# A selective scan in chunks of 512 steps: TensorE sums states two units behind in place of three

## The chip, the core and the metric

The kernel runs on one core of one Trainium2 chip. The metric is the device time of one execution, in microseconds (us). The core's engines run side by side and wait for each other on semaphores: TensorE (PE, with PEld for its weight loads), VectorE (DVE), ScalarE (ACT) and GpSimd (POOL). SyncE (SP) issues all DMAs.

## The reference, cut to what matters

```python
proj = x @ x_proj_w.T + x_proj_b                 # x: (4, 2048, 256)
dt_r, Bm, C = jnp.split(proj, [64, 64 + 16], axis=-1)
dt = softplus(dt_r @ dt_proj_w.T + dt_proj_b)
dA = exp(einsum('bld,dn->bldn', dt, -exp(A_log)))
dBX = (dt * x)[..., None] * Bm[:, :, None, :]
# scan along l:  h[l] = dA[l] * h[l-1] + dBX[l]
y = einsum('bldn,bln->bld', h, C)
x = layernorm(x + y)
x = layernorm(x + einsum('bsd,od->bso', x, ternary(weight) * alpha) + bias)
```

## The kernel before, in words

The 8192 rows are cut into 16 chunks of 512 steps. A chunk has 16 units of work: 2 groups of 8 of the 16 states, times 2 halves of 128 of the 256 features (together four "streams"), times 4 pieces of 128 steps. So there are 256 units. A unit goes through four engines:

1. TensorE, `fill` (L851, 16 matmuls): forms the unit's inputs in one of two PSUM tiles `dbx`.
2. VectorE: `add_past` (L663) adds what the stream's piece before left over, and `scan` (L678) runs the recurrence over 128x1024 elements into one of four SBUF tiles `states`.
3. GpSimd: `take_past` (L361 or L366) forms the leftover for the stream's next piece, then L393 multiplies the states by C in place.
4. TensorE, `sum_states` (L879, 8 transposing matmuls): adds the eight states into the bank `y[h]` of the unit's half.

Every engine walks the same list of slots, 16 to a chunk, written out by hand; one slot holds one unit. The table `SLOT` gives the order: streams 0 and 2 take the even slots and 1 and 3 the odd ones, and the last two pieces of stream 3 fall into slots 1 and 3 of the next chunk. "Slot 14" below means the unit of slot 14.

In slot n TensorE issues the fill of unit n+1, then the work of "place 0", then the sum of unit n-LAG, then the work of "place 1". The two places hold the projection and preparation of the next chunk (`prep`: L890, L917, L901, L909, L926, L934) and the layer norms and feed-forward of the chunk before (`post`: L977, and L988 with L990). The waits that matter here:

```python
# fill(n), TensorE          pe.wait_ge(S["scan_ok"], n - 1)     scan n-2 has read this dbx tile
# sum_states(n), TensorE    pe.wait_ge(S["prod_ok"], n + 1)     product n is done
# scan(n), VectorE          dve.wait_ge(S["y_ok"], n - 3)       sum n-4 has read this states tile
```

When both groups of states of a half are summed, ScalarE's `copy_y` (L543) copies the bank `y[h]` to `xs`: y[0] whole after the sum of slot 14, y[1] in two halves, after the sums of slot 15 and of the late slot 3. `start_y` (L864) then opens the bank for the next chunk, and waits for these copies (`y_sum`). The sum of the late unit in slot 1 waits for the first copy of y[1] too. ScalarE walks the slots as well: per slot two of the `decay` exponentials (L416), and `prep` and `post` steps among them, such as `proj` (L502) at the end of slot 0.

The inputs of `fill`, `u_stack`, go through DRAM: ScalarE makes them in two halves, SyncE writes each with one DMA (L242) and reads it back with eight (L251), all in SyncE's own order. The second half is first needed by the fill that stands in slot 3 of the next chunk.

Of the kernel before, what the change touches and what calls it, by code (L numbers as in the profile page):

```python
# [56 lines left out]
EXP_LN_SET = 6  # L57
SCRATCH = 256
EARLY = 1
LAG = 3  # L60


SLOT = {0: (0, 0), 2: (0, 1), 4: (0, 2), 6: (0, 3), 5: (1, 0), 7: (1, 1), 9: (1, 2), 11: (1, 3),
# [61 lines left out]
def walk(ch, s, d):  # L125

    n = unit(ch, s) + d
    return (Chunk(PLACES[n][0]), PLACES[n][1]) if 0 <= n < len(PLACES) else None


def selective_scan_ternary_kernel(nc, x, x_t, xproj_t, xproj_b, dtw_t, dt_b, a_log, ffn_t, alpha, ffn_b,
                                  u_scr, b_scr, c_scr, out):
    with ExitStack() as ctx:  # L133
# [272 lines left out]
        def _(act):  # L406
# [130 lines left out]
            def copy_y(c, h, ts, last):  # L537

                part = xs[c.par][:, ts, h * P:(h + 1) * P]
                if c.off >= 2:  # L540
                    act.wait_ge(S["stored"], c.times(32, -32))
                act.wait_ge(S["y_ok"], unit(c, last) + 1)
                nc.scalar.activation(part, y[h][:, ts, :], ACT.Copy).then_inc(y_sum[h], 1)  # L543

            def rstd_of(c, k, q):

                m, ts = 2 * k + q, slice(q * QT, (q + 1) * QT)
                act.wait_ge(S["mv_ok"], c.times(2 * LT, (m + 1) * QT))
                if c.off or k:
                    act.wait_ge(S["shift_ok"], c.times(4, m - 1))  # L550
                nc.scalar.activation(rstd[:, ts], moments[:, ts, 1], ACT.Ln, bias=eps_col[:]).then_inc(S["lnv_ok"], 1)  # L551
                act.wait_ge(S["lnv_ok"], c.times(4, m + 1))
                nc.scalar.activation(rstd[:, ts], rstd[:, ts], ACT.Exp, scale=-0.5).then_inc(S["rstd_ok"], 1)

            def normalise(c, q):
                act.wait_ge(S["shift_ok"], c.times(4, q + 1))
                for t in range(q * QT, (q + 1) * QT):
                    nc.scalar.activation(xs[c.par][:, t, :], xs[c.par][:, t, :], ACT.Identity,  # L558
                                         bias=shift[:, t:t + 1], scale=rstd[:, t:t + 1]).then_inc(S["xn_ok"], 1)

            def normalise_out(c, q):
                act.wait_ge(S["shift_ok"], c.times(4, 2 + q + 1))
                for t in range(QT):
                    tt = q * QT + t
                    nc.scalar.activation(xs[c.par][:, tt, :], misc[q][:, t * D:(t + 1) * D], ACT.Identity,  # L565
                                         bias=shift[:, tt:tt + 1], scale=rstd[:, tt:tt + 1]).then_inc(S["out_ok"], 1)

            def xn_transposed(c, q):
                act.wait_ge(S["xnt_ps"], c.times(2, q + 1))
                if c.off or q:  # L570
                    act.wait_ge(S["ffn_ps"], c.times(LT, q * QT))
                act.wait_ge(S["dt_ok"], preps(c) * 2)
                nc.scalar.activation(xnt[:], misc[q][:, :].rearrange("p (h l) -> p h l", h=H),  # L573
                                     ACT.Copy).then_inc(S["xnt_ok"], 1)
# [3 lines left out]
                return min(c.off + 3, NCH)  # L578

            def post(c, s, place):  # L580
                if (s, place) == (2, 0):
                    copy_y(c, 0, slice(0, LT), LAST_SLOT[2])
                if (s, place) == (3, 0):
                    copy_y(c, 1, slice(0, QT), UPC - 1)
                if (s, place) == (7, 0):
                    copy_y(c, 1, slice(QT, LT), LAST_SLOT[3])
                if (s, place) == (5, 1):
                    rstd_of(c, 0, 0)
                if (s, place) == (7, 0):
                    normalise(c, 0)  # L590
                if (s, place) == (9, 0):
                    xn_transposed(c, 0)
                if (s, place) == (9, 1):
                    rstd_of(c, 0, 1)
                if (s, place) == (10, 1):
                    normalise(c, 1)
                if (s, place) == (12, 1):
                    xn_transposed(c, 1)
                    rstd_of(c, 1, 0)
                if (s, place) == (13, 1):  # L600
                    normalise_out(c, 0)
                if (s, place) == (15, 1):
                    rstd_of(c, 1, 1)
                if (s, place) == (16, 1):
                    normalise_out(c, 1)

            def slot(i, s):
                k = s % 4
                for place in range(2):
                    for late in range(2):  # L610
                        if (i + (-1 - late)).exists():
                            post(i + (-1 - late), s + late * UPC, place)
                    for early in range(2):
                        if (i + (1 + early)).exists():
                            prep(i + (1 + early), s - early * UPC, place)
                    if place == 0 and s < 12 and i.exists():
                        decays(i, 1 + s // 4, k)
                    if place == 0 and s >= 12 and (i + 1).exists():
                        decays(i + 1, 0, k)
# [215 lines left out]
        def _(pe):  # L835
            def fill(i, s):

                c, g, ls = at(i, s)
                n, r = unit(i, s), ring(i, s, 2)
                h, ng = g % H, g // H  # L840
                if g == 0 and ls in (0, NLS // 2):
                    pe.wait_ge(u_in[ls // (NLS // 2)], c.times(16 * PAIRS, 16 * PAIRS))
                if g == 0 and ls == 0:
                    pe.wait_ge(S["b_in"], c.times(16 * BL, 16 * BL))
                if not isinstance(n, int) or n >= 2:
                    pe.wait_ge(S["scan_ok"], n - 1)
                for k in range(LS // BL):
                    blk = ls * (LS // BL) + k
                    for b in range(G // GB):
                        n0 = ng * G + b * GB  # L850
                        last = nc.tensor.matmul(dbx[r][:, b, :, k * BL:(k + 1) * BL].rearrange("p g l -> p l g"),  # L851
                                                u_stack[c.par][:, blk, h * P:(h + 1) * P],
                                                b_diag[c.par][:, blk, :, n0:n0 + GB],
                                                start=(k == 0), stop=(k == LS // BL - 1), skip_group_check=True)
                last.then_inc(S["dbx_ok"], 1)
# [13 lines left out]
            def sum_states(i, s):  # L869

                c, g, ls = at(i, s)
                h, ng = g % H, g // H
                if ng == 0 and ls == 0:
                    start_y(c, h)
                pe.wait_ge(S["prod_ok"], unit(i, s) + 1)
                if g == STREAMS - 1 and ls == NLS // 2:
                    pe.wait_ge(y_sum[h], c.times(2, 1))
                for n in range(G):
                    last = nc.tensor.matmul(y[h][:, ls, :], states[ring(i, s, 4)][:, n, :], ident[:], is_transpose=True,  # L879
                                            start=False, stop=(ng == NG - 1 and n == G - 1), skip_group_check=True)  # L880
                last.then_inc(S["y_ok"], 1)
# [126 lines left out]
            def slot(i, s):  # L1008
                for place in range(2):
                    if at(i, s) is not None:  # L1010
                        nxt = walk(i, s, 1)
                        if place == 0 and nxt is not None:
                            fill(*nxt)
                        old = walk(i, s, -LAG)
                        if place == 1 and old is not None:
                            sum_states(*old)
                    for late in range(2):
                        if (i + (-1 - late)).exists():
                            post(i + (-1 - late), s + late * UPC, place)
                    for early in range(2):  # L1020
                        if (i + (1 + early)).exists():
                            prep(i + (1 + early), s - early * UPC, place)
# [18 lines left out]
            for s in range(4):  # L1041
                slot(end, s)
            for d in range(LAG - 1, -1, -1):
                sum_states(*walk(end, 3, -d))
# [30 lines left out]
```

## Time and profile before

| | |
|---|---|
| median of 3 runs | 870.59 us (870.29 to 874.12) |
| profiled execution: its time, its span | 871.66 us, 869.9 us |
| busy: DVE, PE, POOL, ACT, PEld | 745.2, 713.0, 669.5, 612.5, 611.8 us |
| one chunk in the steady part, from the scan of slot 2 at 503.58 to the next at 553.32 | 49.74 us |
| mean granted TensorE clock | 0.953 of full |

The profile is of one execution, 1.07 us above the median of the runs; 1.8 us of its time lie outside the span. The first scan starts at 49.11 us and the last ends at 848.51 us, so 799 us hold the 256 units.

### The profile page before, as it was taken

Reading aid. Unit: us, or ns where it says so; the run is one execution under the profiler, and the core shown is the slowest. Engines: PE = TensorE matmul, PEld = TensorE weight load, DVE = VectorE, ACT = ScalarE, POOL = GpSimd, SP = SyncE. Lnnn points to the kernel's source line nnn. Section 1 sums busy time; section 2 is a strip of 40 time slices with the busy share of each in tenths; the row PEclk is TensorE's granted clock in tenths of the full one; section 3 lists DMA queues with packets and bytes.
Section 4 is the critical chain, followed back from the end, with each engine's and each line's share of the span. In section 5 each row is a group of like instructions: output and inputs, shape, how many; then the busy total and the mean of one; then the engine's idle time right before and its main releaser. Section 6 shows DMA issues by size and latency. Waiting matters only on the chain.

```text
span 869.9 us, 19794 instructions
## 1 busy us (share of the span) xinstructions
PE 713.0 (82%) x7202; PEld 611.8 (70%) x7202; DVE 745.2 (86%) x968; ACT 612.5 (70%) x1204; POOL 669.5 (77%) x570
## 2 busy tenths in 40 slices
PE   2358889798888979888897979889798988888875
PEld 1147778687777868777786868777687877777763
DVE  6138999998989899999989999998998999899982
ACT  2537677867778786877867687787778777786633
POOL 0027988787888878888887888888787888888971
PEclk8558999999999999999999999999999999999996
DMA  2696959596876949698794968879495877969200
GB/s 70 115 201 150 194 144 170 159 203 161 172 187 146 219 106 196 154 200 171 154 214 97 184 173 187 176 139 221 120 185 146 187 175 143 216 129 197 67 25 25
DMA packets 189061, 136.49 MB, mean 157 GB/s; under 512 B 85218, under 2 KB 168484, under 8 KB 188964
## 3 DMA queue, kind: packets, MB, share of 16 engines
q1 hardware_dynamic: 188964, 135.23, 71.8%
q8 instruction: 57, 0.93, 0.5%
q14 instruction: 40, 0.33, 0.1%
HBM read 111.59 MB, written 23.59 MB: 155 GB/s over the span
## 4 chain that ended last, share of the span: by engine, by line
POOL 73%; issue 21%; DVE 2%; PE 1%; POOLq 1%; ACT 1%; ACTq 0%; DVEq 0%
POOL states L393 66%; POOL past L361 5%; POOL a_first L376 1%; POOL carry L366 1%; PE misc L990 1%; POOLq L392 0%; DVE b_diag L785 0%; DVE b_diag L784 0%; POOLq L360 0%; POOLq L133 0%; PE y L879 0%; PE misc L977 0%; ACT e_t L573 0%; PE misc L988 0%; PE misc L917 0%
## 5 line engine op out<-in xcount | busy, mean ns | idle before, releaser
L678 DVE TENSOR_TENSOR_SCAN states<-decay,dbx 128x1024 f32<-128x1024 f32 x256 | 584.1, 2282 | 83.4 <-PE y L879 50.0
L393 POOL TENSOR_TENSOR states<-states,c_all 128x1024 f32<-128x1024 f32 x256 | 605.0, 2363 | 24.1 <-DVE states L678 5.3
L851 PE MATMUL dbx<-b_diag,u_stack 128*128 128x64 bf16 x4096 | 276.1, 248 | 68.5 <-DVE states L678 50.0
L416 ACT ACTIVATE decay<-dtt,a_neg 128x508 f32<-128x508 f32 x512 | 332.1, 710 | 0.0
L851 PEld LDWEIGHTS dbx<-b_diag,u_stack 128*128 128x128 bf16 x4096 | 245.4, 123 | 100.8 <-DVE states L678 63.7
L879 PE MATMUL y<-ident,states 128*128 128x128 f32 x2048 | 274.0, 278 | 4.5 <-POOL states L393 4.5
L879 PEld LDWEIGHTS y<-ident,states 128*128 128x128 f32 x2048 | 239.0, 144 | 29.8 <-issue 15.7
L361 POOL TENSOR_TENSOR past<-a_first,states 128x8 f32<-128x8 f32 x192 | 41.6, 216 | 110.3 <-DVE states L678 108.1
L551 ACT ACTIVATE rstd<-moments,eps_col 128x2 f32<-128x2 f32 x64 | 18.8, 294 | 81.2 <-DVE moments L745 81.1
L990 PE MATMUL misc<-w_ffn,e_t 128*128 128x256 f32 x256 | 73.9, 412 | 0.0
L917 PE MATMUL misc<-proj,dtw 65*128 65x256 f32 x128 | 38.8, 428 | 29.9 <-ACT b_parts L488 18.3
L461 ACT ACTIVATE u_parts<-misc 128x512 bf16<-128x512 f32 x32 | 19.1, 596 | 47.6 <-PE misc L926 47.6
L990 PEld LDWEIGHTS misc<-w_ffn,e_t 128*128 128x128 f32 x256 | 44.3, 193 | 11.5 <-issue 0.4
L917 PEld LDWEIGHTS misc<-proj,dtw 65*128 65x128 f32 x128 | 22.9, 199 | 39.0 <-issue 20.7
L565 ACT ACTIVATE xs<-misc,shift,rstd 128x256 f32<-128x256 f32 x64 | 32.7, 561 | 20.0 <-DVE shift L756 20.0
L926 PE MATMUL misc<-ident,ut 128*128 128x128 f32 x128 | 23.8, 315 | 18.8 <-DVE ut L711 18.8
L890 PE MATMUL misc<-xt,w_proj 128*112 128x512 f32 x64 | 37.5, 673 | 0.0
L558 ACT ACTIVATE xs<-xs,shift,rstd 128x256 f32<-128x256 f32 x64 | 34.9, 594 | 3.1 <-DVE shift L756 1.6
L663 DVE TENSOR_TENSOR dbx<-dbx,past 128x8 f32<-128x8 f32 x192 | 29.9, 156 | 8.0 <-PE dbx L851 7.0
L934 PE MATMUL misc<-u_parts,neg_ident 128*128 128x512 bf16 x64 | 25.3, 395 | 12.3 <-ACT u_parts L465 10.6
L376 POOL TENSOR_TENSOR a_first<-a_neg,dtt 128x32 f32<-128x32 f32 x64 | 14.8, 253 | 26.6 <-ACT dtt L453 26.6
L926 PEld LDWEIGHTS misc<-ident,ut 128*128 128x128 f32 x128 | 16.4, 159 | 25.8 <-DVE ut L711 25.2
(70 smaller groups left out, 567.3 us busy)
## 6 DMA issues: line engine op xcount, KB each, us to landing
c_all<-c_scr SPq DMA_DIRECT2D x128, 512.0 KB, 6.4
u_stack<-u_scr SPq DMA_DIRECT2D x256, 128.0 KB, 6.4
u_scr<-u_parts SPq DMA_DIRECT2D x32, 384.0 KB, 5.4
xt<-in_x_t SPq DMA_DIRECT2D x16, 512.0 KB, 5.7
out_y<-xs SPq DMA_DIRECT2D x32, 256.0 KB, 6.4
b_diag<-b_scr SPq DMA_DIRECT2D x256, 8.0 KB
b_scr<-b_parts SPq DMA_DIRECT2D x16, 128.0 KB, 2.0
c_scr<-proj SPq DMA_DIRECT2D x16, 32.0 KB, 5.4
```

The source lines that it names most:

```text
L361: nc.gpsimd.tensor_tensor(past[:, ring(i, s + 2, 2), :], a_first[c.par][:, h, ng * G:(ng + 1) * G, ls + 1], end, ALU.mult).then_inc(S["pas ...
L393: nc.gpsimd.tensor_tensor(h[:], h[:], c_all[:, g // H, ls], ALU.mult).then_inc(S["prod_ok"], 1)
L416: nc.scalar.activation(decay[g][:, :, j, 1:LS], dtt[c.par][:, h, :].rearrange("p (s l) -> p s l", l=LS)[:, :, 1:LS], ACT.Exp, scale=a_neg[ ...
L558: nc.scalar.activation(xs[c.par][:, t, :], xs[c.par][:, t, :], ACT.Identity, bias=shift[:, t:t + 1], scale=rstd[:, t:t + 1]).then_inc(S["x ...
L565: nc.scalar.activation(xs[c.par][:, tt, :], misc[q][:, t * D:(t + 1) * D], ACT.Identity, bias=shift[:, tt:tt + 1], scale=rstd[:, tt:tt + 1 ...
L678: nc.vector.tensor_tensor_scan(out=states[r][:].rearrange("p g l -> p (g l)"), data0=decay[g][:, ls].rearrange("p g l -> p (g l)"), data1= ...
L851: last = nc.tensor.matmul(dbx[r][:, b, :, k * BL:(k + 1) * BL].rearrange("p g l -> p l g"), u_stack[c.par][:, blk, h * P:(h + 1) * P], b_d ...
L879: last = nc.tensor.matmul(y[h][:, ls, :], states[ring(i, s, 4)][:, n, :], ident[:], is_transpose=True, start=False, stop=(ng == NG - 1 and ...
L890: last = nc.tensor.matmul(misc[0][0:PROJ, :], w_proj[:, h, :], xt[c.par][:, h, :], start=(h == 0), stop=(h == H - 1))
L917: last = nc.tensor.matmul(misc[q][:, h * QL:(h + 1) * QL], dtw[0:RANK + 1, h * P:(h + 1) * P], proj[0:RANK + 1, q * QL:(q + 1) * QL], star ...
L926: last = nc.tensor.matmul(misc[q][:, at_d:at_d + P], ut[:, h, t * P:(t + 1) * P], ident[:], is_transpose=True, start=(t == 0 and h == 0), ...
L990: last = nc.tensor.matmul(o, xnt[:, h, t * P:(t + 1) * P], w_ffn[:, h, :], start=False, stop=(h == H - 1))
```

## The change

The constant `LAG` goes from 3 to 2: in slot n TensorE sums unit n-2, not n-3. Two of the three copies out of the y banks stand one slot earlier in ScalarE's list. The copy of the first half of y[1] stays where it was. `start_y` moves with the sum it belongs to. Nothing else differs; the lists of VectorE, GpSimd and SyncE are the same.

```diff
-LAG = 3
+LAG = 2
...
             def post(c, s, place):
-                if (s, place) == (2, 0):
+                if (s, place) == (1, 0):
                     copy_y(c, 0, slice(0, LT), LAST_SLOT[2])
                 if (s, place) == (3, 0):
                     copy_y(c, 1, slice(0, QT), UPC - 1)
-                if (s, place) == (7, 0):
+                if (s, place) == (6, 0):
                     copy_y(c, 1, slice(QT, LT), LAST_SLOT[3])
```

On TensorE, from slot 0 to slot 2 of a chunk, the order before was this (`dbx` with a number is a fill, `states` with a number is the tile that a sum reads; slot 2 scans into states0, slot 3 into states1):

```order
L851 MATMUL dbx1<-b_diag1,u_stack1 128x16x4 x16
L890 MATMUL misc0<-xt1,w_proj 112x512
L879 MATMUL y1<-ident,states3 128x128 x8
L851 MATMUL dbx0<-b_diag0,u_stack0 128x16x4 x16
L917 MATMUL misc0<-proj,dtw 128x256 x2
L879 MATMUL y0<-ident,states0 128x128 x8
L851 MATMUL dbx1<-b_diag1,u_stack1 128x16x4 x16
L901 MATMUL misc1<-ident,proj 128x112 x4
L879 MATMUL y1<-ident,states1 128x128 x8
L909 MATMUL misc1<-b_parts,neg_ident 128x4x16
```

And now, at the same place:

```order
L851 MATMUL dbx1<-b_diag1,u_stack1 128x16x4 x16
L890 MATMUL misc0<-xt1,w_proj 112x512
L879 MATMUL y0<-ident,states0 128x128 x8
L851 MATMUL dbx0<-b_diag0,u_stack0 128x16x4 x16
L917 MATMUL misc0<-proj,dtw 128x256 x2
L879 MATMUL y1<-ident,states1 128x128 x8
L851 MATMUL dbx1<-b_diag1,u_stack1 128x16x4 x16
L901 MATMUL misc1<-ident,proj 128x112 x4
L864 MATMUL y0<-ident,xt0 128x128 x4
L879 MATMUL y0<-ident,states2 128x128 x8
L909 MATMUL misc1<-b_parts,neg_ident 128x4x16
```

The sum that reads states0 stood behind the fill of slot 2 (dbx0) and L917; now it stands ahead of both. The opening of y[0] (L864) came one slot later before.

On ScalarE, from slot 0 to slot 2 of the same chunk, the copy out of y[0] (L543 with `128x4x128`) stood here before:

```order
L565 ACTIVATE xs0<-misc1,shift,rstd 128x256 x2
L502 ACTIVATE proj<-misc0,proj_bias 112x512
L416 ACTIVATE decay1<-dtt0,a_neg 128x4x127 x2
L433 ACTIVATE e_t<-misc0 128x512
L435 ACTIVATE e_t<-e_t 128x512
L543 ACTIVATE xs1<-y0 128x4x128
L441 ACTIVATE w_t<-e_t 128x512
L478 ACTIVATE b_parts<-misc1 128x4x3x16
```

Now:

```order
L565 ACTIVATE xs0<-misc1,shift,rstd 128x256 x2
L502 ACTIVATE proj<-misc0,proj_bias 112x512
L543 ACTIVATE xs1<-y0 128x4x128
L416 ACTIVATE decay1<-dtt0,a_neg 128x4x127 x2
L433 ACTIVATE e_t<-misc0 128x512
L435 ACTIVATE e_t<-e_t 128x512
L441 ACTIVATE w_t<-e_t 128x512
L478 ACTIVATE b_parts<-misc1 128x4x3x16
```

The copy has moved ahead of one pair of decays and of the two steps on `e_t`.

## Rows read from the trace of the kernel before

**Rows 1.** The page, part 4: the chain that ended last, by engine.

```profile
POOL 73%; issue 21%; DVE 2%; PE 1%; POOLq 1%; ACT 1%; ACTq 0%; DVEq 0%
```

**Rows 2.** Waits, whole run: who waited for whom, total us, times, longest.

```profile
DVE states L678 <- PE y L879: 50.0, 71, 1.7
...
PE dbx L851 <- DMA u_stack<-u_scr: 18.5, 4, 12.2
...
DVE states L678 <- ACT decay L416: 11.8, 29, 0.6
PE misc L917 <- ACT proj L502: 11.6, 15, 1.8
```

**Rows 3.** Groups of VectorE in one chunk, 503.58 to 553.32: busy, mean ns | idle before.

```profile
L678 DVE TENSOR_TENSOR_SCAN states<-decay,dbx 128x1024 f32<-128x1024 f32 x16 | 36.5, 2282 | 3.9 <-PE y L879 3.0 <-ACT decay L416 0.9
```

**Rows 4.** Timeline of VectorE, slots 11, 15, 1 to 3: start, us, instruction, idle before.

```profile
532.27 2.29 DVE L678 TENSOR_TENSOR_SCAN states<-decay,dbx 128x1024 f32<-128x1024 f32 x1 [0.73 <-PE y L879]
...
544.25 2.29 DVE L678 TENSOR_TENSOR_SCAN states<-decay,dbx 128x1024 f32<-128x1024 f32 x1 [0.35 <-ACT decay L416]
...
551.79 0.15 DVE L663 TENSOR_TENSOR dbx<-dbx,past 128x8 f32<-128x8 f32 x1
553.32 2.29 DVE L678 TENSOR_TENSOR_SCAN states<-decay,dbx 128x1024 f32<-128x1024 f32 x1 [1.38 <-PE y L879]
...
556.18 2.28 DVE L678 TENSOR_TENSOR_SCAN states<-decay,dbx 128x1024 f32<-128x1024 f32 x1
```

**Rows 5.** Timeline of TensorE's matmuls, slots 11, 12, 14, 15, 1, 2 and 3.

```profile
532.19 1.06 PE L851 MATMUL dbx<-b_diag,u_stack 128*128 128x64 bf16 x16
...
535.23 1.06 PE L851 MATMUL dbx<-b_diag,u_stack 128*128 128x64 bf16 x16
...
536.56 1.04 PE L879 MATMUL y<-ident,states 128*128 128x128 f32 x8
...
543.08 1.04 PE L879 MATMUL y<-ident,states 128*128 128x128 f32 x8
543.96 1.06 PE L851 MATMUL dbx<-b_diag,u_stack 128*128 128x64 bf16 x16
544.82 1.09 PE L890 MATMUL misc<-xt,w_proj 128*112 128x512 f32 x2
545.75 1.04 PE L879 MATMUL y<-ident,states 128*128 128x128 f32 x8
...
549.42 1.07 PE L851 MATMUL dbx<-b_diag,u_stack 128*128 128x64 bf16 x16
551.18 1.13 PE L917 MATMUL misc<-proj,dtw 65*128 65x256 f32 x4 [0.69 <-ACT proj L502]
552.15 1.04 PE L879 MATMUL y<-ident,states 128*128 128x128 f32 x8
553.02 1.06 PE L851 MATMUL dbx<-b_diag,u_stack 128*128 128x64 bf16 x16
...
555.76 1.05 PE L851 MATMUL dbx<-b_diag,u_stack 128*128 128x64 bf16 x16 [0.38 <-DVE states L678]
```

**Rows 6.** Timeline of GpSimd (the product of slot 15) and ScalarE, same chunk.

```profile
546.91 2.36 POOL L393 TENSOR_TENSOR states<-states,c_all 128x1024 f32<-128x1024 f32 x1
...
550.44 0.69 ACT L502 ACTIVATE proj<-misc,proj_bias 112x512 f32<-112x512 f32 x1
...
556.90 0.37 ACT L543 ACTIVATE xs<-y 128x256 f32<-128x256 f32 x1
```

**Rows 7.** Slots 10 to 2: length, busy us by engine, clock, DMA share, GB/s.

```profile
529.12:553.32 24.20, 23.24 (x231) 19.66 (x229) 20.74 (x28) 17.60 (x35) 21.40 (x17) 1.00 1.04 178
```

**Rows 8.** SyncE's issues of u_stack's second half and of the save before.

```profile
523.63 0.48 SPq L242 DMA_DIRECT2D u_scr<-u_parts  x1
...
542.51 3.88 SPq L251 DMA_DIRECT2D u_stack<-u_scr  x8
```

**Rows 9.** The page, part 6: issues, KB each, median us from issue to landing.

```profile
u_stack<-u_scr SPq DMA_DIRECT2D x256, 128.0 KB, 6.4
```

## The prediction, made before the changed kernel ran

> **What bounds the kernel now.** I read the chain that ended last first. It gives GpSimd 73% and "issue" 21% [rows 1]. That chain names GpSimd because every product is followed by the next scan's wait, but the 21% are GpSimd waiting with nothing of its own to do. So I looked next at who waits for whom. VectorE, which runs the scans, waits 50.0 us in 71 waits for sums on TensorE, and 11.8 us in 29 waits for decays on ScalarE [rows 2]. In one chunk of 49.74 us the scans stand idle 3.9 us, 3.0 of it for sums [rows 3].
>
> The decay waits are of two kinds. The one in slot 15 is in truth a wait for a sum: the scan starts at 544.25 [rows 4], and the sum that frees its states tile runs from 543.08 for 1.04 us, to 544.12 [rows 5]. That is 0.13 us before the scan, as for the other scans that a sum releases: in slot 2 the sum ends at 553.19 [rows 5] and the scan starts at 553.32 [rows 4]. So 0.35 us per chunk of the "decay" waits belong to sums, and the removable wait is 3.0 + 0.35 = 3.35 us per chunk, 6.7% of it.
>
> Why a sum is late is seen in slot 2. The scan needs the fill of its own slot and the sum of the unit four back. On TensorE the fill starts at 549.42 and is done after 1.07; then L917 waits 0.69 us for `proj`, runs, and only then comes the sum at 552.15 [rows 5]. The scan's own input had been ready since 551.94, when `add_past` (551.79, 0.15) was done. It waited 1.38 us for the sum alone [rows 4]. In slots 11, 12 and 14 the feed-forward stands in L917's place.
>
> **The change part by part.** With LAG 2 the sum that scan n needs stands ahead of fill n, not behind it. The scan needs the fill anyway, so the wait for a sum as such goes: gain 3.35 us per chunk. No instruction is added or removed.
>
> What comes instead is TensorE's own pace. A fill, the place 0 work and a sum still have to run in each slot, and fill n now has to wait for all of it. I walk the new order from the fill of slot 12, which starts at 532.19 right behind other TensorE work and stays there. Prices are distances between starts where TensorE does not idle [rows 5]: a slot with feed-forward, fill to fill, 3.04 (532.19 to 535.23); slot 12's fill and transposes to its sum 1.33 (535.23 to 536.56); a sum 0.87 (552.15 to 553.02); a fill 0.86 (543.96 to 544.82); a projection half 0.93 (544.82 to 545.75); L917 0.97 (551.18 to 552.15). Slots 11, 13 and 14 take 3.04 each, slot 12 takes 1.33 + 0.87 = 2.20, slots 15 and 0 take 0.86 + 0.93 + 0.87 = 2.66 each, slot 1 takes 0.86 + 0.97 + 0.87 = 2.70. The sum is 19.34, so the fill of slot 3 starts at 551.53 in place of 553.02 and ends 1.06 later, at 552.59. TensorE gains only 1.49 us here: what it did not idle before it cannot save.
>
> VectorE, with 3.35 us of waits gone, would start the scan of slot 2 at 553.32 - 3.35 = 549.97 and that of slot 3 at 556.18 - 3.35 = 552.83 [rows 4]. But slot 3's `add_past` needs the fill, so it comes at about 552.7. About 0.6 us of VectorE work lie there (slot 2's scan ended at 553.32 + 2.29 = 555.61, slot 3's started at 556.18 [rows 4]). The scan starts at about 553.3: 0.5 us are lost again. In slots 3 to 8 VectorE has more steps of its own and TensorE fewer, so TensorE catches up. Net: 3.35 - 0.5 = 2.85 us per chunk.
>
> L917's wait for `proj`, 11.6 us in 15 waits [rows 2], goes in the walk: `proj` ended at 551.13 [rows 6] and follows a VectorE step of slot 0, 1.97 us earlier now (3.35 less slot 2's 1.38), so it is there by 549.2, while TensorE reaches L917 at 551.53 - 0.87 - 0.97 = 549.7. If it stayed, 11.6 us would come back; below, it costs nothing. I take nothing, and keep 11.6 for the range.
>
> The copies: the one of y[0] moves with its sum, ahead of two decays, and delays the steps on `e_t` by its own length; they lead to VectorE work of slot 2, which by the walk waits for the fill anyway. The copy of the first half of y[1] is not moved, while the sum that waits for it is. It starts at 556.90 and takes 0.37 [rows 6]; the new place of that sum is right behind the fill at 555.76 [rows 5], at 556.62, so TensorE waits about 0.65 us there. Behind it stand slot 4's fill and L917, where TensorE has time. I take 0, with 0.65 as the other bound.
>
> The DMAs: from slot 10 to slot 2 the 16 DMA engines are busy at a share of 1.04 [rows 7]. The second half of `u_stack` is issued from 542.51 to 546.39 [rows 8] and lands, with the median of 6.4 [rows 9], at about 552.8 (an estimate); the fill that needs it starts at 555.76 [rows 5]. That fill moves forward by at most the 1.49 of the fill ahead of it, so a reserve of 3.0 becomes 1.5. The chain that feeds it starts with the save at 523.63 [rows 8], ahead of the stretch that shrinks, and gains nothing from it. TensorE has waited for `u_stack` four times already [rows 2]. Bounds: 0 if the reserve holds, 1.49 us in each chunk if it is gone. Since it is half gone and the waits are few, I take a fifth of the upper bound, 0.3 per chunk.
>
> The sum: of 16 chunks the first and the last lack parts of the pattern, so I count 14.5 (14.5 x 3.35 = 48.6 us, of the 50.0 + 14.5 x 0.35 = 55 us of waits for sums in the whole run; the rest stays uncounted). 14.5 x (2.85 - 0.3) = 37 us. The profiled execution took 871.66 us, so 834.7; it lay 1.07 above the median, so the median should come out at 833.6. I say 833.5 us, 4.3% faster.
>
> TensorE's row is where I chose between two readings. Its matmuls are busy 23.24 of 24.20 us, its weight loads 19.66 [rows 7]. The Trainium skill (Perfetto Trace Analysis, section Identifying the Most-Contended Engine) says that matmul busy time is no good measure of TensorE's headroom and weight-load busy time is. By that rule of the Trainium skill, TensorE could shrink to 19.66, below VectorE's 20.74, no loss of 0.5 would arise, and the time would be 822. The distances between starts decide against it here, since they hold no overlap.
>
> **The rivals.**
> *TensorE is not in the way* (the fill of slot 3 is in time, the DMAs too): the whole 3.35 x 14.5 = 48.6 us, 822 us. For it: slots 3 to 8 leave slack that can carry over. Against: the walk. The rule of the Trainium skill above (Perfetto Trace Analysis) leads here.
>
> *Fills bind earlier or the DMAs do*: `proj` stays late (11.6), or `u_stack` arrives late by up to 1.49 x 14.5 = 21.6 in place of my 4.4. Time 845 to 851, both 862. For it: the DMA share of 1.04. Against: DMA time is free in slots 3 to 8.
>
> *The product gates TensorE, and it gets slower.* A sum now follows its product by one slot less, and behind a waiting sum stands a fill. Take slot 15: its product ended at 546.91 + 2.36 = 549.27 [rows 6], by now 1.97 earlier, 547.3; its sum stands at 551.53 - 0.87 = 550.7. The reserve is 3.4 us here. If every sum waited, three slots would take scan 2.29, product 2.36 with 0.37 ahead of it (544.25 + 2.29 to 546.91 [rows 4, 6]), sum 0.87, fill 1.06 and about 0.6 of VectorE: 7.6 us, against 3 x 49.74 / 16 = 9.3 now. It decides only if TensorE's other work and its waits inside that loop pass 1.7 us, which slots with L917 and the wait on the unmoved copy could reach. Two such slots a chunk, each 2 us late beyond the gain of 2.85, would make 871.7 + 14.5 x (4 - 2.85) - 1.1 = 887.
>
> *Nothing changes*: the sums' waits turn into waits for fills one for one. Against: fill n has nothing new ahead of it but a sum that was there before.
>
> **How the numbers follow.** My forecast, 828 to 843: 0.55. TensorE not in the way, 817 to 828: 0.15. Fills or DMAs bind, 843 to 866: 0.16. No change within 0.5%, which is about what a measurement of this kernel can tell: 0.06. Slower: 0.08. Faster is 0.55 + 0.15 + 0.16 = 0.86. The range of 8 in 10 runs from 817, where all waits go with a margin for sums outside the pattern, to 855, where one of the two bounds above has come true.
>
> **What would show it.** In the profile after, VectorE's wait for L879 should be nearly gone; a wait of `add_past` (L663) for L851 of about 0.5 us per chunk should appear, in slot 3; a chunk should take about 47.2 us; L917's wait for `proj` should shrink; the decay wait in slot 8 should stay, that in slot 15 go. The prediction fails if L851 waits for `u_stack` in most chunks, or if L879 waits for products.

## The result, and the profile after

| | before | after |
|---|---|---|
| median | 870.44 us (868.74 to 874.12, 4 runs) | 839.76 us (839.46 to 843.21, 4 runs) |
| ratio of the times, 95% interval | | 0.9631 [0.9608, 0.9654] |
| profiled execution: time, span | 871.66 us, 869.9 us | 839.77 us, 838.0 us |
| a chunk in the steady part, scan of slot 2 to scan of slot 2 (median of 15) | 49.77 us | 47.46 us |
| slot 8 to the next slot 2 (median of 15; sum) | 30.20; 447.0 us | 27.86; 416.1 us |
| slot 2 to slot 8 (median; sum of the same 15 chunks) | 19.57; 303.5 us | 19.59; 302.4 us |

The change takes 3.7% off. The prediction was 833.5 us, 4.3% off, in a range of 817 to 855. Between the two profiled executions 31.9 us went, where 37 were predicted. All of it comes out of one stretch of the chunk, slot 8 to slot 2, with 30.9 us. Slot 2 to slot 8 gave 1.1 us, and that is a balance of other things: four such stretches of before were 0.7 to 1.1 us longer than the rest, 3.6 us together, and in the one shown below the mean granted clock was 0.92, full speed (2.4 GHz) with a piece at 1.2 GHz, in place of 1.00. After has none of these, its first stretch is 0.8 shorter, and five others are longer by 2.9 us together (the part on the DMA term below). The way to the first slot 2 became 1.4 us longer and the tail 1.3 us shorter. The first scan came at 49.1 to 51.0 us in all the profiles of this study and by no rule of lag or order, so I count that to the spread between runs.

The length of one stretch, busy time of TensorE, its weight loads, VectorE, ScalarE and GpSimd, clock, share of the DMA engines and GB/s, before, chunk 4 from slot 2 to slot 8:

```profile
203.38:223.71 20.33, 16.01 (x168) 14.26 (x166) 18.94 (x25) 16.94 (x36) 14.69 (x13) 0.92 0.45 127
```

The same view after, slot 8 to slot 2 of a chunk in the middle:

```profile
505.44:533.31 27.87, 26.12 (x268) 22.70 (x266) 26.64 (x37) 19.77 (x39) 25.52 (x21) 1.00 0.95 180
```

VectorE (the third busy time, 26.64) now leaves 1.2 us free there. The page after, part 4:

```profile
POOL 73%; issue 22%; DVE 2%; PE 2%; POOLq 1%; ACT 1%; ACTq 0%; DVEq 0%
```

The chain's shares are within a point of those of before [rows 1], though 32 us have gone: this chain runs through GpSimd either way, and where the wait sat cannot be read from it. The waits of after (total us, times, longest) tell it:

```profile
DVE stats L738 <- PE misc L990: 20.6, 31, 4.0
...
PE dbx L851 <- DMA u_stack<-u_scr: 18.0, 6, 12.7
...
DVE dbx L663 <- PE dbx L851: 9.1, 4, 5.4
DVE states L678 <- ACT decay L416: 8.3, 14, 1.3
...
PE y L879 <- POOL states L393: 6.2, 6, 3.8
PE misc L917 <- ACT proj L502: 5.9, 15, 1.6
...
PE y L879 <- ACT xs L543: 2.7, 9, 0.3
```

The first line of [rows 2], scans that wait 50.0 us for sums, has no successor. In its place stands a wait that the prediction never spoke of: the statistics of the layer norm on VectorE (`tile_stats`, L738) wait for the feed-forward's second matmul pair (L990). In one chunk it is 1.0 us, by VectorE's groups from one slot 2 (485.85) to the next (533.31). The scans' own idle time, 3.9 us in [rows 3], is down to 0.8:

```profile
L678 DVE TENSOR_TENSOR_SCAN states<-decay,dbx 128x1024 f32<-128x1024 f32 x17 | 38.8, 2280 | 0.8 <-ACT decay L416 0.5
...
L738 DVE BATCH_NORM_STATS2 stats<-misc 128x6 f32<-128x256 f32 x4 | 1.7, 427 | 1.0 <-PE misc L990 1.0
```

VectorE's timeline after shows where (slots 11 and 12, 14's statistics and 15, then 2 and 3):

```profile
513.89 2.29 DVE L678 TENSOR_TENSOR_SCAN states<-decay,dbx 128x1024 f32<-128x1024 f32 x1
516.09 0.16 DVE L663 TENSOR_TENSOR dbx<-dbx,past 128x8 f32<-128x8 f32 x1
516.97 0.43 DVE L738 BATCH_NORM_STATS2 stats<-misc 128x6 f32<-128x256 f32 x1 [0.72 <-PE misc L990]
517.32 2.27 DVE L678 TENSOR_TENSOR_SCAN states<-decay,dbx 128x1024 f32<-128x1024 f32 x1
...
525.25 0.43 DVE L738 BATCH_NORM_STATS2 stats<-misc 128x6 f32<-128x256 f32 x1 [0.33 <-PE misc L990]
525.60 2.27 DVE L678 TENSOR_TENSOR_SCAN states<-decay,dbx 128x1024 f32<-128x1024 f32 x1
...
533.31 2.29 DVE L678 TENSOR_TENSOR_SCAN states<-decay,dbx 128x1024 f32<-128x1024 f32 x1
535.52 0.17 DVE L663 TENSOR_TENSOR dbx<-dbx,past 128x8 f32<-128x8 f32 x1
```

In slot 14 of the kernel before, the same statistics ran without a wait, and the scan behind them waited 0.35 us [rows 4]:

```profile
543.48 0.42 DVE L738 BATCH_NORM_STATS2 stats<-misc 128x6 f32<-128x256 f32 x1
```

So at this place 0.35 us of waiting for a sum became 0.33 us of waiting for the feed-forward. Slot 11 of the same chunk, before:

```profile
533.39 1.13 PE L990 MATMUL misc<-w_ffn,e_t 128*128 128x256 f32 x4
...
534.65 0.43 DVE L738 BATCH_NORM_STATS2 stats<-misc 128x6 f32<-128x256 f32 x1
```

Here the second L990 ends at 534.52 and the statistics start 0.13 us behind it, the same distance by which the prediction knew the waits for sums. So they had nothing to spare: the scan ahead of them had waited 0.73 us for its sum [rows 4], and without that wait the statistics wait 0.72.

The scans of slots 2, 11 and 14 now start 2.45 us behind the one ahead (3.74, 3.15 and 2.87 before; medians), slot 12's 3.43 in place of 3.25. Slot 3, where the prediction looked for the loss, shows none: its `add_past` at 535.52 does not wait.

TensorE's timeline after, from the fill of slot 12 on, and then to the fill of slot 3:

```profile
514.50 1.06 PE L851 MATMUL dbx<-b_diag,u_stack 128*128 128x64 bf16 x16
515.49 0.28 PE L988 MATMUL misc<-dtw,ones_low 3*128 3x256 bf16 x1
515.70 1.13 PE L990 MATMUL misc<-w_ffn,e_t 128*128 128x256 f32 x4
...
517.54 1.06 PE L851 MATMUL dbx<-b_diag,u_stack 128*128 128x64 bf16 x16
...
531.16 1.06 PE L851 MATMUL dbx<-b_diag,u_stack 128*128 128x64 bf16 x16
532.51 1.13 PE L917 MATMUL misc<-proj,dtw 65*128 65x256 f32 x4 [0.29 <-ACT proj L502]
...
534.36 1.06 PE L851 MATMUL dbx<-b_diag,u_stack 128*128 128x64 bf16 x16
```

From the fill of slot 12 (514.50) to that of slot 3 (534.36) TensorE took 19.86 us; the walk said 19.34. Nearly all of the difference stands at L917, which still waits for `proj`: from the fill ahead of it to L917 it is 1.35 us, where the walk has 0.86. Between the two fills the trace shows no other idle time of TensorE: the statistics wait because TensorE is at its pace.

### The profile page after: what moved, and what is told of

Same layout as the page of the kernel before. It is cut to its first block, busy times and chain, and to the rows that moved or that the text cites. A ratio compares the mean times of both kernels' runs of the same rounds, so it can differ in the third digit from the quotient of the medians.

```text
span 838.0 us, 19794 instructions
## 1 busy us (share of the span) xinstructions
PE 702.1 (84%) x7202; PEld 610.5 (73%) x7202; DVE 746.6 (89%) x968; ACT 610.5 (73%) x1204; POOL 666.2 (80%) x570
## 4 chain that ended last, share of the span: by engine, by line
POOL 73%; issue 22%; DVE 2%; PE 2%; POOLq 1%; ACT 1%; ACTq 0%; DVEq 0%
POOL states L393 65%; POOL past L361 5%; POOL a_first L376 1%; POOL carry L366 1%; PE misc L990 1%; DVE b_diag L785 0%; DVE b_diag L784 0%; POOLq L360 0%; POOLq L392 0%; POOLq L133 0%; PE misc L917 0%; PE y L879 0%; PE misc L977 0%; ACT e_t L573 0%; PE misc L988 0%
## 5 line engine op out<-in xcount | busy, mean ns | idle before, releaser
L851 PE MATMUL dbx<-b_diag,u_stack 128*128 128x64 bf16 x4096 | 274.8, 247 | 41.8 <-DVE states L678 23.6
L851 PEld LDWEIGHTS dbx<-b_diag,u_stack 128*128 128x128 bf16 x4096 | 248.9, 123 | 60.8 <-DVE states L678 30.9
L879 PE MATMUL y<-ident,states 128*128 128x128 f32 x2048 | 271.7, 276 | 9.0 <-POOL states L393 6.2
L879 PEld LDWEIGHTS y<-ident,states 128*128 128x128 f32 x2048 | 236.3, 143 | 36.0 <-issue 18.1
L990 PE MATMUL misc<-w_ffn,e_t 128*128 128x256 f32 x256 | 73.9, 412 | 0.0
L990 PEld LDWEIGHTS misc<-w_ffn,e_t 128*128 128x128 f32 x256 | 44.3, 193 | 11.4 <-issue 0.4
L917 PE MATMUL misc<-proj,dtw 65*128 65x256 f32 x128 | 38.5, 426 | 16.3 <-ACT b_parts L488 10.3
L926 PE MATMUL misc<-ident,ut 128*128 128x128 f32 x128 | 21.8, 295 | 28.2 <-DVE ut L711 28.2
L738 DVE BATCH_NORM_STATS2 stats<-misc 128x6 f32<-128x256 f32 x64 | 27.0, 425 | 20.6 <-PE misc L990 20.6
L917 PEld LDWEIGHTS misc<-proj,dtw 65*128 65x128 f32 x128 | 23.2, 202 | 26.0 <-issue 12.7
L926 PEld LDWEIGHTS misc<-ident,ut 128*128 128x128 f32 x128 | 14.4, 147 | 35.9 <-DVE ut L711 35.6
```

Source lines behind the costliest of these rows:

```text
L917: last = nc.tensor.matmul(misc[q][:, h * QL:(h + 1) * QL], dtw[0:RANK + 1, h * P:(h + 1) * P], proj[0:RANK + 1, q * QL:(q + 1) * QL], star ...
L926: last = nc.tensor.matmul(misc[q][:, at_d:at_d + P], ut[:, h, t * P:(t + 1) * P], ident[:], is_transpose=True, start=(t == 0 and h == 0), ...
L990: last = nc.tensor.matmul(o, xnt[:, h, t * P:(t + 1) * P], w_ffn[:, h, :], start=False, stop=(h == H - 1))
```

## The experiments

Times are medians of four timed runs; each ratio is against runs of the kernel before on the same chip.

**The lag alone, and the copies alone.** The first kernel is the one before with only

```diff
-LAG = 3
+LAG = 2
```

> The lag of 2 alone, all three copies where they stood before. If the whole gain comes from the sum that stands ahead of the fill, the time stays within 0.5% of the changed kernel (839.8 us): the copy out of y[0] then runs behind L435, still ahead of the opening of y[0], and that of y[1] meets TensorE in slots 7 to 8, where it idles over 1 us. Rival: the copies are needed for the gain, since the opening of a bank waits for them one slot earlier; then L864 shows waits for L543 and 0.5 to 1 us per chunk come back, 847 to 855 us.

Measured: 841.46 us, ratio 0.9642 [0.9623, 0.9661]; a chunk 47.45 us. That is the changed kernel's time within the measurement, as expected. The lag is the whole gain.

The second is the changed kernel with

```diff
-LAG = 2
+LAG = 3
```

> The copies one slot earlier, with the lag of 3 of before. The copy out of y[0] then stands on ScalarE ahead of the sum that it waits for by about 2 us (ScalarE is there at 551.1, the sum ends at 553.2), so the steps on e_t behind it come some 2 us later in each chunk. If the gain is the lag's alone, this is no gain at all but a loss of 1 to 2 us per chunk, 885 to 900 us. Rival, the copies give part of the gain: 855 to 865 us.

Measured: 880.76 us, ratio 1.0092 [1.0071, 1.0114]: a loss, below the expected size. A chunk takes 50.46 us. Slot 8 to 2 is unchanged (30.19), slot 2 to 8 is 0.73 longer. Waits of this kernel:

```profile
ACT xs L543 <- PE y L879: 30.6, 14, 3.1
...
DVE misc L690 <- ACT e_t L435: 14.5, 16, 3.4
```

The moved copy now waits on ScalarE for a sum that is not there yet, `e_t` stands behind it, and VectorE's step L690, which stands between the scans of slots 2 and 3, waits for `e_t`. Copies moved ahead of their sums cost time, and where the sums came forward too, nothing was gained over leaving the copies where they were.

**Is the statistics' wait the missing gain?** The changed kernel, with the statistics of the first tile of a feed-forward pair moved one slot on, beside those of the second:

```diff
             if place == 0 and s in STATS:
-                tile_stats(c, *STATS[s])
+                k, q, t = STATS[s]
+                if k == 0:
+                    tile_stats(c, k, q, t)
+                elif t:
+                    tile_stats(c, k, q, 0)
+                    tile_stats(c, k, q, 1)
```

> The changed kernel, with VectorE's statistics of the first row tile of each feed-forward pair moved one slot back, beside those of the second, so that slots 11 and 14 no longer wait for the second pair of L990. Theory: the gain that is missing, 0.95 us per chunk, is this wait, which the wait for the sums had covered; 14.5 x 0.95 = 14 us come back, 826 us. Rival, TensorE's own pace: the wait moves to the fill of slot 3 (0.5 us per chunk of it), about 832 us. Rival, the DMAs of u_stack: nothing gained, 838 to 840 us, and more waits of L851 for u_stack.

Measured: 837.19 us, ratio 0.9594 [0.9573, 0.9615]. The theory fell. The wait itself went from 20.6 to 6.5 us, but slot 8 to 2 shrank only from 27.86 to 27.48. VectorE from the scan of slot 12 to that of slot 13, and TensorE's fill of slot 13 (L856 is this kernel's L851):

```profile
513.66 2.29 DVE L678 TENSOR_TENSOR_SCAN states<-decay,dbx 128x1024 f32<-128x1024 f32 x1
516.04 0.17 DVE L663 TENSOR_TENSOR dbx<-dbx,carry 128x8 f32<-128x8 f32 x1
516.17 0.76 DVE L738 BATCH_NORM_STATS2 stats<-misc 128x6 f32<-128x256 f32 x2
...
517.08 2.29 DVE L678 TENSOR_TENSOR_SCAN states<-decay,dbx 128x1024 f32<-128x1024 f32 x1
```

```profile
514.88 1.06 PE L856 MATMUL dbx<-b_diag,u_stack 128*128 128x64 bf16 x16
```

The scan ahead of slot 12's is now 2.45 us back, so the 0.72 is gone there. But VectorE has both statistics between these two scans, and `add_past` starts 2.38 us behind its scan, not 2.20 as behind slot 11 in the changed kernel (513.89 to 516.09): the fill ends at 514.88 + 1.06 = 515.94, 0.10 ahead of it. The next thing that VectorE takes from TensorE is just in time or late, in pieces too small for a line of the waits. So what is lost moved to slots 13 and 0 (scan to scan 3.41 and 3.39, 2.80 in the changed kernel) and not, as the rival on TensorE's pace had it, to slot 3 (2.89 in both). The second loss is at a DMA:

```profile
PE dbx L856 <- DMA u_stack<-u_scr: 24.9, 10, 12.7
```

TensorE's fill of slot 4, two slots after the scan of slot 2 at 530.26:

```profile
535.08 1.07 PE L856 MATMUL dbx<-b_diag,u_stack 128*128 128x64 bf16 x16 [0.98 <-DMA u_stack<-u_scr]
```

Slot 2 to 8 came out above 19.58 by up to 1.7 us in eight chunks, 7.7 us in all: in seven of them, with 7.5 us, TensorE came to the second half of `u_stack` before it had landed.

**The same move in the kernel before** (LAG 3), to tell whether the statistics were free there.

> The same move of the statistics in the kernel before, with its lag of 3. Theory: there the wait for the second L990 lies inside the wait for the sum that stands behind it on TensorE, so nothing is gained: 870 us, within 0.5%, and the scans of slots 12 and 15 wait for sums longer by what the statistics no longer wait. Rival, the statistics' wait costs time of its own: 856 to 860 us.

Measured: 880.35 us, ratio 1.009 [1.0068, 1.0113]. This missed both the theory (nothing gained) and the rival (a gain): it is a loss. Slot 8 to 2 grew by 0.44 us. The scans' wait for sums is

```profile
DVE states L678 <- PE y L884: 62.9, 72, 1.4
```

in place of 50.0 [rows 2]. The statistics of slot 11 had run in time in which the scan of slot 12 waited for its sum anyway: without them it comes 3.25 us behind the one ahead, as before. In their new place they cost VectorE 0.33 (slot 13's scan at 3.15, 2.82 before).

**One step further, LAG 1:**

```diff
-LAG = 2
+LAG = 1
```

> The changed kernel with a lag of 1: in slot n TensorE sums unit n-1. No scan waits for a sum with a lag of 2 any more, so there is nothing more to win; what a sum waits for is its product, which with a lag of 2 ends 1.6 to 3.0 us ahead of it. A slot takes 2.97 us, so most sums would now wait for GpSimd, 0.5 us on average, and the fills stand behind them. Theory: slower than the changed kernel by 1.5 to 5%, 852 to 882 us, and L879's waits for L393 grow from 6 us to over 60. Rival, products are early enough: 838 to 842 us.

Measured: 894.02 us, ratio 1.0251 [1.0216, 1.0287]: slower, by more than expected. A chunk takes 51.05 us, 3.59 more than with LAG 2. The waits of this kernel:

```profile
PE y L879 <- POOL states L393: 91.8, 121, 3.8
...
DVE stats L738 <- PE misc L990: 35.7, 32, 4.1
```

TensorE's timeline ahead of slot 4, VectorE's there, and two rows of GpSimd and ScalarE:

```profile
521.77 1.07 PE L879 MATMUL y<-ident,states 128*128 128x128 f32 x8 [2.52 <-POOL states L393]
522.70 1.06 PE L851 MATMUL dbx<-b_diag,u_stack 128*128 128x64 bf16 x16
```

```profile
519.65 2.27 DVE L678 TENSOR_TENSOR_SCAN states<-decay,dbx 128x1024 f32<-128x1024 f32 x1
523.87 0.17 DVE L663 TENSOR_TENSOR dbx<-dbx,past 128x8 f32<-128x8 f32 x1 [1.94 <-PE dbx L851]
...
525.38 2.28 DVE L678 TENSOR_TENSOR_SCAN states<-decay,dbx 128x1024 f32<-128x1024 f32 x1
```

```profile
516.70 2.39 POOL L393 TENSOR_TENSOR states<-states,c_all 128x1024 f32<-128x1024 f32 x1
...
521.26 0.37 ACT L543 ACTIVATE xs<-y 128x256 f32<-128x256 f32 x1
```

The profile puts the sum's wait of 2.52 us down to a product. But this is the sum of slot 1's unit, and its own product had ended at 516.70 + 2.39 = 519.09, 2.7 us ahead of it. What ended 0.14 us ahead of it, at 521.63, is ScalarE's copy of the first half of y[1], for which this sum waits too and which this edit leaves where it was. The fill stands behind the sum, `add_past` behind the fill, and the next scan comes 5.73 us after the last (3.65 with LAG 2): 2.08 of the 3.59 us. The Trainium skill (PSUM — Partial Sum Buffer, section Engine vs sequencer instructions) says that matmuls start and complete in program order; this trace agrees, as the fill at 522.70 starts right behind the sum that waited. Thirteen such waits, 32.7 us, stand in the first line of the waits above under the wrong name.

Another 0.44 us is lost at slot 3, where the opening of y[0] (L864) now stands ahead of the fill. The remaining 1.1 us, at slots 12 and 15, fit the slower rival: the sums of slots 4, 6, 7, 8, 12 and 15 start 0.05 us behind their products (medians), TensorE comes 0.6 us later to slot 12's fill than with LAG 2, counted from the scan of slot 8, and the statistics' wait for the feed-forward grows from 20.6 to 35.7 us. So the rival's mechanism is there, but with at most a third of the loss. How LAG 1 would do with its copies moved forward once more was not run. At LAG 2 sums that wait for products are nearly absent: 6.2 us in 6 waits, 3.8 of them one wait.

**TensorE's pace, by taking work off TensorE.** The changed kernel without the bias of the feed-forward (L988, one small matmul in four slots of a chunk). The bias is left out of the result.

```diff
-                nc.tensor.matmul(o, ones_low[bias_rows, :]..., start=True, stop=False)
...
-... start=False
+... start=(h == 0)
```

> The changed kernel without the four bias matmuls L988 of the feed-forward in each chunk (the bias is left out of the result): 4 x 0.21 = 0.84 us less for TensorE from slot 10 to slot 14, nothing less for another engine. Theory: the 1.0 us per chunk that is missing between slots 8 and 2 is TensorE's pace, which shows as the statistics' wait; 0.75 of it goes, 27.86 to 27.1 us, 14.5 times 11 us, of which the wait for u_stack takes back some 4: 830 to 835 us. Rival, the place of the statistics alone: the run with late statistics would have had it back, and here at most 0.2 us per chunk go, 836 to 840 us.

Measured: 826.85 us, ratio 0.9485 [0.9457, 0.9514], more gain than expected. Slot 8 to 2 takes 26.72 us; this kernel there:

```profile
500.01:526.73 26.72, 24.74 (x264) 22.13 (x262) 26.52 (x37) 19.78 (x39) 25.41 (x21) 1.00 0.95 183
```

VectorE is busy 26.52 of 26.72, and 26.72 is below the 26.85 that 30.20 less the removable 3.35 would leave: nothing is left of the loss. The statistics' wait is 4.4 us in 2 waits. I had priced the bias at 0.21 us, the distance from L988 to L990. TensorE's rows of this kernel say more:

```profile
513.61 1.06 PE L851 MATMUL dbx<-b_diag,u_stack 128*128 128x64 bf16 x16
...
516.33 1.07 PE L851 MATMUL dbx<-b_diag,u_stack 128*128 128x64 bf16 x16
```

Fill to fill is 2.72 here and 3.04 with the bias (514.50 to 517.54, after). So each bias matmul cost 0.32, mostly because the fill ahead of it also takes 0.99 to the next start (514.50 to 515.49, after), not 0.87 (513.61 to 514.48 here): 1.3 us per chunk taken off, of which 1.14 came back before VectorE bound.

**The DMA part.** Two kernels on top of the one with late statistics. The first loads the second half of `u_stack` from the third chunk on for only 1 of every 16 partitions; the others keep what an earlier chunk left there, so the result is another one.

```diff
+                    some = 1 if q and c.off >= 2 else BL
...
-                    ... p * BL:(p + 1) * BL ... src[UPART[p]]
+                    ... p * BL:p * BL + some ... src[UPART[p]][0:some]
```

> The kernel with the late statistics, and the second half of u_stack loaded for one in sixteen partitions from the third chunk on (the rest keeps old values, so the result is another). Theory: in the run with late statistics the stretch from slot 2 to slot 8 takes up to 1.7 us more than 19.58 in eight chunks, 7.7 us in all, and that is the wait for u_stack; it goes to 0: 829 to 831 us. Rival, that excess is something else, such as TensorE coming late out of slot 2: 836 to 838 us.

Measured: 832.70 us, ratio 0.9548 [0.9521, 0.9576]. That is above the 829 to 831 expected and well below the rival's 836. From the third chunk on slot 2 to 8 is 19.57 to 19.60 in all chunks but one (19.78): of the 6.3 us of excess that lay there 0.2 are left. So the excess was the wait for `u_stack`. The first two chunks, whose loads are whole in both runs, came out 3.5 us longer here than in the run with late statistics alone.

The second keeps the whole transfer and only changes SyncE's order: the load of the first half, the save and the load of the second half are each issued ahead of the `c_all` loads of the same slot.

```diff
 # slot 9
+u_load(nxt, 0)
 c_load(nxt, 0, 1, ...)
-u_load(nxt, 0)
...
 # slot 11, then 13: u_save(nxt, 1), u_load(nxt, 1) likewise ahead of c_load
```

> The kernel with the late statistics, and SyncE issues u_stack's loads and its second save ahead of the three loads of c_all that stood before them in slots 9, 11 and 13 (c_all lands over 18 us ahead of its use). Theory: the loads of c_all hold up the chain of u_stack, some 2 to 3 us of it; without them ahead, the waits go as when the load is cut short, 829 to 832 us, faster than the changed kernel and than before. Rival, the DMA engines are full in that stretch whatever the order, so the chain ends no earlier: 836 to 838 us.

Measured: 834.06 us, ratio 0.9557 [0.9536, 0.9578], between the 829 to 832 expected and the rival's 836 to 838. Slot 2 to 8 is 19.58 to 19.60 (19.77 once) from the third chunk on. SyncE's issues in one chunk (start, us), first with late statistics alone, then with the new order:

```profile
467.43 0.43 SPq L242 DMA_DIRECT2D u_scr<-u_parts  x1
...
476.10 4.83 SPq L251 DMA_DIRECT2D u_stack<-u_scr  x8
```

```profile
463.82 0.38 SPq L242 DMA_DIRECT2D u_scr<-u_parts  x1
...
473.18 3.75 SPq L251 DMA_DIRECT2D u_stack<-u_scr  x8
```

TensorE's waits for `u_stack` in that last kernel:

```profile
PE dbx L856 <- DMA u_stack<-u_scr: 16.8, 2, 12.6
```

Counted from the chunk's scan of slot 8 (454.04 and 453.78), the save goes out 3.35 us earlier and the load 2.66; the medians over twelve chunks are 2.0 and 2.6. No byte less is moved, and the share of the DMA engines from slot 10 to slot 2 does not fall (1.02 to 1.07, medians). Only the two waits of the start are left. The `c_all` loads that were put back had landed 16 us or more ahead of their use, and still land 11 us or more ahead. The kernel's interval lies below the changed kernel's. Of what it gains over that one, the late statistics give about half (0.9631 to 0.9594, intervals that overlap) and the order of issue the other half (to 0.9557, again with intervals that overlap). Of the kernels here that leave nothing out it is the fastest.

## Why the prediction was right, and where it missed

**The removed wait was right.** The scans' wait for L879 is gone altogether, and the "decay" wait of slot 15 went with it while that of slot 8 stayed: 29 waits became 14 [rows 2]. So the wait of slot 15 had been a sum's, as the 0.13 us between them said. The run without the bias bears out the size too: slot 8 to 2 without the 3.35 us is 30.20 - 3.35 = 26.85, and with TensorE relieved it ran in 26.72.

**The step that failed is the 0.5 us lost again at slot 3's `add_past`, and with it the net of 2.85 us per chunk.** The measured net is 30.20 - 27.86 = 2.34, so TensorE's pace takes 1.0 us, twice the term, and it takes it at slots 11 and 14, where the statistics wait for the feed-forward (0.72 and 0.33). The walk over TensorE itself held but for L917 (19.86 against 19.34). What failed was comparing it with VectorE at the scan inputs of slots 2 and 3 alone. VectorE takes something else from TensorE in that stretch, the feed-forward's result, and I put the full 3.35 us of gain on VectorE without walking its order past those two steps. By then it had lost 1.0 and came to slot 3 late enough to find the fill ready, if only just: the fill ends at 534.36 + 1.06 = 535.42, 0.10 us ahead of `add_past`. The wait that the prediction named as its sign, 0.5 us of `add_past` for L851 in slot 3, did not appear. That this is TensorE's pace and not the place of the statistics rests on two runs: moving the statistics gave back 0.38 us of slot 8 to 2, taking 1.3 us of TensorE work away gave 1.14 with the statistics where they were.

**The count was off too.** I took 14.5 chunks. The stretch slot 8 to 2 gained 30.9 us, 13.2 times 2.34: twelve gained the full amount, the first 1.2, the second 0.7 and the last 1.0. In the second the mean granted clock was 0.94 in after, again full speed with a piece at the lower level:

```profile
123.92:153.43 29.51, 26.93 (x256) 23.31 (x255) 28.71 (x36) 19.88 (x39) 24.72 (x21) 0.94 0.99 175
```

With both errors: -37 us, +3.0 (0.21 per chunk less than the 2.55 that was summed, 14.5 times), +3.0 (1.3 chunks), -0.9 (start, tail and slot 2 to 8) gives -31.9. The total is nearer than its terms, and that is luck. For slot 8 to 2 alone 14.5 x 2.85 = 41.3 us of gain were forecast and 30.9 came. But the DMA term, which belongs to slot 2 to 8, was summed at 4.4 us of loss and came to 1.9, and the clock in four stretches of before gave 3.6 that were in no term.

**The DMA term of 0.3 us per chunk was an upper estimate here.** TensorE's waits for `u_stack` are 18.0 us in 6, against 18.5 in 4 [rows 2]; without the longest of each, 5.3 against 6.3. But more of them now fall into the steady part. In the changed kernel slot 2 to 8 exceeds 19.59 by 2.9 us in five chunks together. In four of them TensorE's fill of slot 4 waits for `u_stack`, 0.18 to 0.98 us, 1.9 in all, and the excess is of the same size. In the fifth, the second chunk, no such wait stands; most of its 1.05 us is the decay wait of slot 8, 1.33 us in place of 0.50. So the wait behind the DMA term came to 1.9 us in the run, where 4.4 had been summed. The reserve that the prediction worked out was nearly used up all the same: with 0.38 us per chunk more speed, the late-statistics kernel lost 7.5 us to it. The DMA engines' share of 1.04 [rows 7] had pointed at them; the order of issue was what counted, since the load came early enough once SyncE issued it first.

**L917's wait for `proj`** was taken as gone. It halved, from 11.6 to 5.9 us. The 0.29 us in slot 1 stands ahead of slot 3's fill, which was in time all the same. **The copies** cost nothing, as taken: TensorE waits 0.30 for the unmoved one (2.7 us in 9 waits; bound 0.65), behind slot 3, where it has time.

**The rivals.** "TensorE is not in the way" gave 822 us, and the rule of the Trainium skill that leads to it (Perfetto Trace Analysis, section Identifying the Most-Contended Engine) would leave TensorE, as an estimate, 27.87 - 22.70 = 5.2 us of room by its weight loads. Here the trace does not agree: 1.3 us less TensorE work per chunk moved the end by 1.14, while the weight loads went from 22.70 to 22.13. "The product gates TensorE" was argued with a loop of three slots. At LAG 2 the sum of unit n stands ahead of the fill of unit n+4, so the loop has four, and more room than I gave it. With LAG 1 it has three, and waits for products do appear, with at most 1.1 of the 3.6 us lost per chunk.

**A reading that carried nothing.** The prediction read the 21% of "issue" in the chain as GpSimd waiting. In the steady chunk from 503.58 on the share is 14.8%; four pieces of it, 43 us together, lie in the first 75 us of the run. No term of the sum rests on it.

## What to carry to other kernels

When a wait is removed, walk the order of both engines to every place where the faster one takes something from the other, not only to the wait that was removed: the first such place takes the time. A start right behind the end of what it takes (0.13 us at the statistics, before) can mark such a place even where the profile shows no wait. Where an instruction waits for several others, compare its start with the end of each: with LAG 1 the profile named a product for a wait that a copy had caused. A wait can also hide work, so an edit that is worth something with the wait gone can cost time with it there (the same move of the statistics went from 0.9631 to 0.9594 with the wait gone, and to 1.009 with it there). Before a DMA is called late for want of bandwidth, look at what stands ahead of it in its queue and has time.

## What the runs showed of the hardware that was not expected

A small bf16 matmul behind sixteen others cost more than its distance to the next start: 0.32 us from fill to fill, where L988 to L990 shows 0.21, mostly because the fill ahead of it takes 0.99 to the next start and 0.87 without it. And a copy on ScalarE that is held up for a sum (30.6 us in 14 waits, copies alone) reached VectorE as 0.73 us per chunk, through activations (L433, L435) that have nothing to do with it but stand behind it.
